# VectorE writes the normalized rows and the bounded sums of the local layers with two-tensor instructions

### What is the reference?

```python
def _layernorm(x, axis=-1, eps=1e-05):
    m = jnp.mean(x, axis=axis, keepdims=True)
    v = jnp.var(x, axis=axis, keepdims=True)
    return (x - m) / jnp.sqrt(v + eps)
...
        def l2norm(t):
            return t / jnp.clip(jnp.linalg.norm(t, axis=-1, keepdims=True), 1e-12)
...
            q = l2norm(q) * qs
            k = l2norm(k) * ksc
            q, k = rotary_xpos(q, k)
            o = local_attention(q, k, v)
            o = o.transpose(0, 2, 1, 3).reshape(b, n, INNER)
            x = x + o @ wo
            h = shift_token(x)
            mu = h.mean(-1, keepdims=True)
            var = h.var(-1, keepdims=True)
            h = (h - mu) / jnp.sqrt(var + 1e-05) * lg + lb
            h = h @ w1 + b1
            a, g = jnp.split(h, 2, axis=-1)
            h = a * jax.nn.gelu(g, approximate=False)
            x = x + h @ w2 + b2
```

### Which lines change?

The lower bound takes its constant from a filled tile `tiny` (128 x 16), and the subtraction and multiplication of `normal` take the inverse deviation as a broadcast tensor in place of a second per-row scalar. GpSimd fills the tile once, and VectorE waits for that once, since a semaphore value already waited for is not waited for again. `normal` writes 32 rows for the feed-forward part, and 8 and 16 rows of x where the first attention ends (second sequence) and where the local layers end.

```diff
+        tiny = rb("b_tiny", [P, 2 * H1])
...
-        b_vzero = sem("b_vzero")
+        b_vzero, b_tiny = sem("b_vzero"), sem("b_tiny")
...
             def clip(n):
                 s = ss[n % RS][:, :]
                 dv.wait_ge(v_own, dv.steps)
-                vec.tensor_scalar(s, s, 1e-24, None, ALU.max).then_inc(b_clip, 1)
+                dv.wait_ge(b_tiny, 1)
+                vec.tensor_tensor(s, s, tiny[:, :], ALU.max).then_inc(b_clip, 1)
...
             def normal(dst, src, st):
-                return vec.tensor_scalar(dst, src, st[:, 6:7], st[:, 8:9], ALU.subtract, ALU.mult)
+                return vec.scalar_tensor_tensor(dst, src, st[:, 6:7], st[:, 8:9].to_broadcast([P, D]), ALU.subtract, ALU.mult)
...
+            gps.memset(tiny[:, :], 1e-24).then_inc(b_tiny, 1)
```

### What does the profiler show before the change?

How to read it: one execution, slowest core, us unless ns; L and a number is a source line. 1 busy time by engine, 2 the same in 40 slices (tenths; PEclk the granted TensorE clock), 3 DMA queues, 4 the chain that set the end, 5 groups by cost and what they waited for, 6 DMA issues and landing times.

```text
span 1240.7 us, 22288 instructions
## 1 busy us (share of the span) xinstructions
PE 1133.2 (91%) x8232; PEld 775.4 (62%) x8232; DVE 857.0 (69%) x1900; ACT 799.5 (64%) x1809; POOL 382.0 (31%) x373
## 2 busy tenths in 40 slices
PE   6999999999999996788998889998788999999997
PEld 3555555554554533566666666666566787888996
DVE  4877767778777725788889998887677446444232
ACT  3466666665666673688988889987344555544442
POOL 3030000001000005777777877876232001001000
PEclk8899999999999998899999999998999999999999
DMA  3341002010100001111111111210310000000000
GB/s 81 79 135 27 11 3 32 8 26 1 27 8 6 1 1 26 30 24 28 32 25 27 25 32 28 59 33 15 98 35 10 1 1 1 10 1 10 1 9 10
DMA packets 35229, 31.51 MB, mean 25 GB/s; under 512 B 16164, under 2 KB 27728, under 8 KB 34736
## 3 DMA queue, kind: packets, MB, share of 16 engines
q1 hardware_dynamic: 34688, 29.88, 10.6%
q10 hardware_dynamic: 432, 0.20, 0.1%
HBM read 12.89 MB, written 1.05 MB: 11 GB/s over the span
## 4 chain that ended last, share of the span: by engine, by line
PE 64%; DVE 22%; ACT 8%; issue 4%; POOL 1%; DMA 0%; SPq 0%; POOLq 0%; ACTq 0%; DVEq 0%
PE psum L263 10%; PE psum L238 10%; PE psum L1290 8%; PE psum L247 8%; ACT b_p L844 4%; DVE a_mx L424 3%; PE psum L756 3%; PE psum L1279 3%; DVE b_t L908 2%; DVE b_mx L962 2%; PE psum L1281 2%; PE psum L1280 2%; PE psum L726 2%; PE psum L1333 2%; PE psum L1309 2%
## 5 line engine op out<-in xcount | busy, mean ns | idle before, releaser
L424 DVE TENSOR_REDUCE a_mx<-psum 128x1 f32<-128x1024 f32 x256 | 304.5, 1220 | 95.8 <-PE psum L263 95.2
L361 ACT ACTIVATE a_p<-psum 128x512 f32<-128x512 f32 x512 | 268.9, 604 | 131.8 <-PE psum L247 131.7
L263 PE MATMUL psum<-a_alone,a_q 128*128 128x512 f32 x512 | 221.1, 439 | 10.5 <-DMA a_alone<-a_k 5.3
L247 PE MATMUL psum<-a_shifted,a_alone 128*128 128x512 f32 x512 | 200.9, 398 | 1.8 <-ACT a_p L361 1.8
L263 PEld LDWEIGHTS psum<-a_alone,a_q 128*128 128x128 f32 x512 | 97.3, 193 | 137.4 <-DVE a_mx L424 86.7
L1451 ACT ACTIVATE d_h<-psum 128x512 f32<-128x512 f32 x128 | 75.9, 598 | 108.9 <-PE psum L1281 104.3
L238 PE MATMUL psum<-a_p,a_v 128*9 128x512 f32 x1024 | 133.8, 595 | 4.5 <-ACT a_oT L401 4.5
L844 ACT ACTIVATE b_p<-psum,b_mx,b_ss 128x128 f32<-128x128 f32 x256 | 115.1, 477 | 15.8 <-DVE b_mx L967 14.8
L1290 PE MATMUL psum<-d_pj,d_h 128*128 128x128 f32 x1024 | 118.5, 275 | 0.8 <-ACT d_h L1451 0.8
L1290 PEld LDWEIGHTS psum<-d_pj,d_h 128*128 128x128 f32 x1024 | 116.8, 192 | 1.9 <-issue 1.2
L247 PEld LDWEIGHTS psum<-a_shifted,a_alone 128*128 128x128 f32 x512 | 96.1, 189 | 29.4 <-ACT a_p L361 14.2
(11 more groups left out here) (198 smaller groups left out, 2234.6 us busy)
## 6 DMA issues: line engine op xcount, KB each, us to landing
b_va<-b_v SPq DMA_DIRECT2D x60, 128.0 KB, 2.3
b_rot<-in_c_rot SPq DMA_DIRECT2D x2, 1024.0 KB, 6.1
d_fc_in<-in_fc_w SPq DMA_DIRECT2D x8, 256.0 KB, 2.8
d_pj<-in_proj_w SPq DMA_DIRECT2D x8, 256.0 KB, 4.9
a_q<-a_hi SPq DMA_DIRECT2D x56, 32.0 KB
a_alone<-a_hi SPq DMA_DIRECT2D x56, 32.0 KB
b_wqkv<-in_wqkv SPq DMA_DIRECT2D x2, 768.0 KB
x<-in_x SPq DMA_DIRECT2D x4, 256.0 KB, 3.6
```

What stands on the lines that cost most here:

```text
L247: mm(out, alone[u // 2 % 2][:, hh, kt * P:(kt + 1) * P], shifted[u % 2][:, :], start=True, stop=True).then_inc(a_soon, 1)
L263: done = mm(out[i], qrows[G % 3][:, q0:q0 + P], alone[G % 2][:, hh, i * BANK:(i + 1) * BANK], start=True, stop=True)
L361: act.activation(probs[t % PROBS][:, :], out, ACTF.Exp, scale=1.0 / float(DH0) ** 0.5).then_inc(a_act, 1)
L424: vec.reduce_max(mx[u % 2][:, qt, hh:hh + 1], psum[:, 2 * (k % 2):2 * (k % 2) + 2, :].rearrange("p a k -> p (a k)"), AXX).then_inc(a_dve, 1)
```

### How long did it take before?

| what | value |
|---|---|
| median of 3 runs | 1239.07 us (1238.44 to 1246.83) |
| profiled execution, its time | 1242.51 us |
| profiled execution, its span | 1240.7 us |
| granted TensorE clock, share of full speed | 0.981 |
| busy in the span: PE / DVE / ACT / POOL | 91% / 69% / 64% / 31% |
| local stage, 480 to 930 us, busy of 450: PE / DVE / ACT / POOL | 388.41 / 375.53 / 351.32 / 315.06 us |

### What did the forecast say?

It took VectorE's chain of waits in the local layers as the bound. Rows 0.4 us slower, bounds unchanged and 1.6 us back from early entry made about -1 us net: 1238 us, range 1222 to 1245.

### What happened to the run time?

Change in run time: +0.45%.

The changed kernel took 1244.49 us (median of 22 executions, 1237.81 to 1250.67) against 1238.58 us of the kernel before (22 executions beside it, 1236.85 to 1246.83): ratio 1.0045, 95% interval 1.0028 to 1.0062. It is slower by 5.9 us, a small loss clear of noise, where a gain of about 1 us was forecast.

The account below looks back on a forecast made before the run.

Parts of the forecast that it names:

- a gain of about 1 us: Whole kernel: net about -1 us, from 0.4 us slower undisturbed rows and 1.6 us back; within 1% had chance 0.78.
- The rows and bounds are on the path, and their length is GpSimd's: Local layers, VectorE chain: normalized rows 11.0%, bound 3.4%; medians 727 and 544 ns exceed undisturbed 337 and 174 through GpSimd.
- A two-tensor instruction is held up as well: VectorE beside GpSimd: same blocking expected, ending where GpSimd ends; the old two-tensor sum took 280 ns at best, 986 at worst.
- the gain of 24 us: Rival, rows and bounds: two-tensor form not held up, 24 us leaves the chain, giving 1215 us; faster by over 1%: 0.16.
- An undisturbed row costs about 350 ns against 337, 0.4 us in all: Normalized rows: estimated from the plain sum's 280 ns and a scalar operand more; 32 x 0.013 = 0.4 us slower.
- The second tensor is let in some tens of ns early, 1.6 us back: Held-up rows: second tensor may enter before GpSimd's last write; 32 x 0.05 = 1.6 us gained.
- the 0.05 us: Held-up rows: assumed gain per row from entering before GpSimd's last write, taken 32 times.
- Nothing else moves: Rest of the kernel: no instruction or wait worth counting removed; one wait on a GpSimd fill added, once.
- the sum: Forecast total: rows 0.4 us slower, bound near 174 ns, 1.6 us back, net about -1 us, 1238 us.

### Why was the prediction wrong?

Main cause of the measured 5.9 us: the new form does not escape GpSimd, so nothing is gained, and each held-up row ends some 65 ns later than before, 1.9 us by the end of the local layers; the larger part, 4.0 us between the two profiles, is TensorE's clock, which stays at half for longer where the local layers drain (0.83 granted from 850 to 910 us against 0.91). The profiled execution is one of 11 of 22 that took 1246.37 to 1250.67 us; of the kernel before 1 of 22 was that slow. With spare matmuls in TensorE's waits there the granted clock was 1.00, and the changed kernel took 1238.65 us, no execution above 1241.00, against 1238.37 us of the kernel before with the same matmuls. Why the change makes the longer stretch at half the clock so frequent is not shown.

*The rows and bounds are on the path, and their length is GpSimd's.* Right. The rows made up 11.0% of the chain in 32 us before and 11.6% after. With GpSimd's sum cut from 1.27 to 0.62 us in the changed kernel, by leaving out half of q's rotation, the mean row fell from 957 to 483 ns and the kernel took 1229.22 us, against 1239.44 us of the kernel before.

*A two-tensor instruction is held up as well.* Right, and it was the step that decided against the gain of 24 us. It was read from one old instruction of that form, 280 ns at best and 986 at worst. The changed rows have a median of 792 ns (before 727) and the bounds one of 543 (before 544). The Trainium skill ("SBUF — State Buffer", Who interferes with whom) says that a VectorE instruction with two SBUF inputs contends with a GpSimd instruction that reads SBUF, as those of a two-port mode do with any; by that section of the Trainium skill no gain was to be had, and this case's rows beside GpSimd's sums agree: 28 of the 32 changed rows end 0.14 to 0.16 us behind a GpSimd instruction.

*An undisturbed row costs about 350 ns against 337, 0.4 us in all.* Nearly right: 341 ns.

*The second tensor is let in some tens of ns early, 1.6 us back.* This is the step that failed, and its sign with it; no row stood behind the 0.05 us. A held-up row of the new form ends later behind GpSimd's end than the old form, not earlier: 0.14 to 0.16 us in place of 0.07 to 0.09, in 28 rows, so that 28 x 0.065 = 1.8 us are lost where 1.6 were to be gained. With the rows alone changed, the local layers lost 2.1 us; with the bounds alone, 0.2. The undisturbed length, 341 against 337, hid this: the two forms differ by 4 ns alone and by 65 ns when held up. Why they differ more when held up is not shown. The Trainium skill ("VectorE: DVE Perf Modes", The perf-mode tier table) gives float32 tensor_scalar in SBUF two elements per cycle and tensor_tensor one, and has no row for the new instruction; if that one counts as a tensor_tensor, an estimate from the 0.96 GHz of the same page of the Trainium skill is 67 ns for the 64 cycles more of a 128-column row. That is near the 65 ns that show when the row is held up, and not the 4 ns that show when it is free.

*Nothing else moves.* Not said, but the sum held it: it had no term for TensorE's clock, the second step that failed, and the larger one, 4.0 us between the two profiles. The profile of the kernel before already showed lower clocks in the slices of its PEclk row where the local layers begin and end. Where they drain, TensorE waits 1.0 to 2.0 us at a time for VectorE, and the clock falls behind such waits. In the comparisons together the kernel before was above 1244 us in 7 of 99 executions, the changed one in 11 of 22. A later end of the local layers may be enough for this without the new form: the kernel before with a VectorE fill of 128 columns behind each row, its local layers 2.3 us longer, took 1243.31 us, with 5 of 12 executions above 1244 us, against 2 of 23 beside it. But no execution of those five was profiled.

What stays open is what decides how long the clock stays at half. The later end alone does not decide it in a single execution. The kernel with the bounds alone changed lost 0.2 us in the steady layers, had 4 of 12 executions above 1244 us, and the one of them that was profiled had the full 0.83 from 850 to 910 us; the kernel with the fill of 128 columns, though later at the same place, had 0.97 in its profile. The kernel before and the changed one have the same matmuls and the same waits up to where their clocks part. The start of an execution takes part in the spread as well: the granted clock from 0 to 60 us, ahead of all that was changed, was 0.83 in four profiles and 0.91 to 0.94 in six, and the feed-forward part began at 520.4 to 520.9 us in the four, at 517.5 to 518.5 us in the six. The kernel before and the changed one are both among the four, and so are the two profiled executions above 1246 us; whether the start and the longer stretch hang together was not tested. And of the 1.9 us that the local layers lose, 0.3 us show between the medians once the spare matmuls stand in the waits.

### What carries over to other kernels?

Before changing the form of a VectorE instruction to get out of GpSimd's way, look in the trace for an instruction that already has the new form, and read its longest case: here 986 ns answered the question at once. Price the new form by its end behind GpSimd's end and not by its undisturbed length: here the two forms differ by 4 ns when free and by 65 ns when held up. Where a pipeline drains and TensorE waits, look at the granted clock before a small difference is explained: here 1.9 us (0.15%) of longer rows came with a median 5.9 us higher (ratio 1.0045). Single times beside their clocks show such groups, and a median that falls between two groups hides them.

### What did the runs show of the hardware that was not expected?

GpSimd's power of 128x16 elements lasts 2.91 us and holds VectorE's instructions up not at all, though it reads and writes SBUF. Timeline of the changed kernel:
```profile
709.94 2.91 POOL L1104 TENSOR_TENSOR b_ss<-b_ss,minus_half 128x16 f32<-128x16 f32 x1
710.02 0.17 DVE L969 SCALAR_TENSOR_TENSOR b_mx<-b_mx,b_ss 128x8 f32<-128x8 f32 x1
...
711.48 0.34 DVE L938 SCALAR_TENSOR_TENSOR x<-x,statb 128x128 f32<-128x128 f32 x1
```
Both VectorE instructions have two inputs from SBUF, lie inside the power's span, and take 0.17 and 0.34 us, as when nothing holds them up. The Trainium skill ("SBUF — State Buffer", Who interferes with whom) says that a VectorE instruction with two SBUF inputs contends with a GpSimd instruction that reads SBUF; the 1.26 us sums agree with that, this power does not.

Small fills of VectorE are nearly free behind a long instruction: fills of 59 and 112 ns in each of 32 rounds lengthened the local layers by 0.5 us each, one of 165 ns by 2.3 us, where profiles with no fill and the old rows differ by up to 0.3 us (340.1 to 340.4).
